# Drawing the band's marks on GpSimd after the first splits of queries and keys

**Profile.** One profiled execution on the slowest core, in us unless ns is written; L12 is line 12 of the kernel. 1 busy time (PEld: TensorE's weight loads), 2 busy tenths in 40 slices (PEclk: granted clock), 3 DMA queues, 4 the chain that ended last, 5 costly groups with the idle time before them and its releaser, 6 DMA issues.

```text
span 334.4 us, 9723 instructions; the slowest of 8 cores (326.0 to 334.4 us)
## 1 busy us (share of the span) xinstructions
PE 302.5 (90%) x3252; PEld 251.0 (75%) x3252; DVE 263.2 (79%) x623; ACT 188.3 (56%) x457; POOL 247.8 (74%) x496
## 2 busy tenths in 40 slices
PE   8858587979998889999989999999999998999993
PEld 3647465866887778988978887887888887888772
DVE  4797956887897778979879878897897887776774
ACT  2423635736766665874845765766657664556330
POOL 9945859968997877896874869977688796667221
PEclk9997979979999999999999999999999999999999
DMA  6777997555448644153475046728211141400001
GB/s 173 187 179 223 167 255 186 155 161 142 120 107 212 161 114 126 45 151 78 134 224 149 15 110 170 194 71 203 61 25 45 49 131 51 108 6 19 17 16 47
DMA packets 48728, 40.02 MB, mean 120 GB/s; under 512 B 6832, under 2 KB 46120, under 8 KB 48680
## 3 DMA queue, kind: packets, MB, share of 16 engines
q1 hardware_dynamic: 45224, 36.27, 41.7%
q10 hardware_dynamic: 3456, 3.15, 3.7%
HBM read 11.65 MB, written 2.10 MB: 41 GB/s over the span
## 4 chain that ended last, share of the span: by engine, by line
PE 55%; SPq 9%; issue 6%; POOL 4%; DMA 4%; DVE 4%; ACT 1%; POOLq 0%; DVEq 0%; ACTq 0%
PE bank_l L771 10%; PE bank_o L706 7%; PE bank_t L692 6%; PE bank_s L668 6%; PE bank_l L790 5%; SPq L464 4%; PE bank_l L734 3%; PE bank_o L715 3%; SPq L527 3%; PE bank_s L734 2%; PE bank_l L632 2%; PE bank_l L645 2%; PE bank_x L780 2%; DVE negmax L989 2%; DMA stack_q<-negmax_T 2%
## 5 line engine op out<-in xcount | busy, mean ns | idle before, releaser
L989 DVE TENSOR_REDUCE negmax<-bank_s 128x4 f32<-128x512 f32 x128 | 85.3, 682 | 16.6 <-PE bank_s L668 15.6
L906 ACT ACTIVATE probs<-bank_t 128x512 f32<-128x512 f32 x128 | 74.1, 600 | 25.6 <-PE bank_o L706 15.3
L1216 POOL TENSOR_SCALAR_AFFINE_SELECT probs<-probs 128x512 f32<-128x512 f32 x64 | 43.1, 686 | 11.7 <-ACT probs L906 11.0
L706 PE MATMUL bank_o<-probs,val 128*32 128x128 f32 x1024 | 37.6, 281 | 2.1 <-POOL probs L1216 1.2
L1221 POOL TENSOR_SCALAR_AFFINE_SELECT probs<-probs 128x256 f32<-128x256 f32 x64 | 27.1, 423 | 12.7 <-ACT probs L906 11.5
L706 PEld LDWEIGHTS bank_o<-probs,val 128*32 128x32 f32 x1024 | 25.8, 111 | 9.3 <-issue 5.0
L790 PE MATMUL bank_l<-wo_sb,hid 128*128 128x256 f32 x128 | 30.8, 384 | 0.7 <-ACT hid L954 0.7
L1240 POOL TENSOR_TENSOR rstd<-vareps,mhalf 128x1 f32<-128x1 f32 x48 | 28.0, 583 | 4.0
L632 PE MATMUL bank_l<-xT_hl,wqkv_hl 128*128 128x256 f32 x192 | 29.9, 301 | 0.5 <-POOL xT_hl L1266 0.5
L668 PE MATMUL bank_s<-stack_k,stack_q 124*128 124x128 bf16 x256 | 24.3, 225 | 5.4 <-DVE negmax L989 2.6
L668 PE MATMUL bank_s<-stack_ctx,stack_x 124*128 124x128 bf16 x256 | 24.4, 221 | 4.9 <-issue 1.8
(11 more groups left out here) (104 smaller groups left out, 741.1 us busy)
## 6 DMA issues: line engine op xcount, KB each, us to landing
stack_q<-part_q SPq DMA_DIRECT2D x48, 128.0 KB, 2.7
stack_ctx<-part_ctx SPq DMA_DIRECT2D x48, 128.0 KB, 3.1
stack_x<-part_x SPq DMA_DIRECT2D x96, 64.0 KB, 2.0
stack_k<-part_k SPq DMA_DIRECT2D x24, 128.0 KB, 2.5
stack_k<-part_k ACTq DMA_DIRECT2D x24, 128.0 KB, 3.2
xT_sb<-in_xT SPq DMA_DIRECT2D x8, 256.0 KB, 3.8
ctxT_sb<-in_ctxT SPq DMA_DIRECT2D x8, 256.0 KB, 3.3
ctxtok_sb<-in_ctx_tok SPq DMA_DIRECT2D x8, 256.0 KB, 3.5
```

The costliest lines, as they stand in the source:

```text
L706: mm = pe.matmul(bank_o[VW * a:VW * a + VW, u * P:(u + 1) * P], val[:, k % 4, HPU * u + a, :], probs[:, u, a, :], start=True, stop=True, t ...
L906: act.activation(probs[:, u].rearrange("p a n -> p (a n)"), bank_t[u % 2][:], ACT.Exp, scale=SCALE).then_inc(exped[i], 1)
L989: dve.tensor_reduce(negmax[i][:, HPU * u:HPU * (u + 1)], bank_s[u % 2][:].rearrange("p (a n) -> p a n", a=HPU), AX_X, ALU.max, negate=True ...
L1216: pool.affine_select(out=pr, in_=pr, compare_op=ALU.is_ge, fill=0.0, base=0, pattern=[[0, HPU], [-1, P]], channel_multiplier=1).then_inc(m ...
```

**Starting point.**

| | us |
|---|---|
| median of 3 runs | 337.36 (335.86 to 338.02) |
| profiled execution | 336.94 |
| its span on the slowest core (core 4) | 334.4 |
| spans of all cores | 326.0 to 334.4 |
| TensorE busy | 302.5 (90%) |
| VectorE busy | 263.2 (79%) |
| GpSimd busy | 247.8 (74%) |
| ScalarE busy | 188.3 (56%) |
| median from issue to landing, `stack_q<-part_q` | 2.7 |

**Task.**

```python
x = _layernorm(x + attn(x))        # 16 heads of 16: qkv = x @ w_qkv + b_qkv
#   scores = where(j >= i, q k^T / 4, -inf); softmax; @ v; @ w_out + b_out
x = _layernorm(x + xattn(x, ctx))  # scores = where(|i - j| > 64, -inf, x ctx^T / 4)
#   softmax; @ ctx; @ W_proj.T + b_proj
x = _layernorm(x + ffn(x))         # 8 experts of 64, the best 2 by x @ gate_w,
#   (silu(x @ Wu) * (x @ Wv)) @ Wo weighted by the softmax of the 2 logits
```

**Patch.**

`draw_band` had the turn 19 in GpSimd's plan; it now has 64.5. Of GpSimd's steps with turns between, `split_qk` of the first queries (50), `split_qk` of the first keys (56) and the second `xT_lower` (64) now come ahead of it; `split_ctx` of the first pair (66) comes right behind it, and then the first `split_maxima` (92). No other plan and no instruction differs.

```diff
 GPSIMD_PLAN = {
     ("draw_causal",): (2,),
     ("xT_lower",): (17, 64, 111, 233, 430, 704, 954, 1222),
-    ("draw_band",): (19,),
+    ("draw_band",): (64.5,),
     ("split_qk",): (50, 56, 102, 120, 182, 215, 315, 335, 516, 604, 921, 942, 1057, 1094, 1365, 1407),
     ("split_ctx",): (66, 160, 276, 731, 939, 1340, 1501, 1668),
```

**Outcome.** Run time went up by 1.7%.

The changed kernel took 343.40 us (median of 4 runs), the kernel before 337.69 us beside it: a ratio of 1.017, 95% interval 1.0112 to 1.0227. That is slower by 1.7%, or 5.7 us.

What follows compares the result with a forecast made beforehand. It took SyncE's fixed-order queue, held by the late context split, to delay TensorE, 90% busy over the span: 4 us late at the transposed scores, less 1.5 made up, leaves 2.5 us, so 339.8 us, range 336.8 to 343.2.

Steps and rivals of the forecast that it cites:

- the path: Start of kernel: late drawing ends the context split 6 us later; SyncE's queue passes this to first maxima, then transposed scores.
- I count 4: First transposed scores, begun at 35.09 before: 3 to 5 us later, taken as 4 as drawing may take 7 to 8 us.
- The start at 18.2: GpSimd's moved drawing, behind the second xT_hl, was to fill 18.2 to about 27.5 us.
- the early splits were clear of VectorE: First two GpSimd splits, free to run at about 13.6 us, with VectorE's copies of the marks out of their way.
- the 0.6 us of gain that was expected: GpSimd's second xT_hl, at 17.58 before, gains about 0.6 us, as ScalarE delivers its upper half at 16.98.
- about 1.5 us made up: TensorE's gaps up to about 60 us were to make up about 1.5 us of the 4, leaving 2.5 us.
- The way to a faster time: Early VectorE (first maxima some 3 us sooner) and GpSimd's used gaps outweigh the late queue: 335.5 us.
- The likeliest case, within 1%: Whole kernel's time within 1% of before: chance 0.56, against 0.38 for slower and 0.06 for faster by over 1%.

Runs made afterwards that it cites:

- the second set of runs of the change: The changed kernel as it is, run again on another chip beside the run that splits the context first: 343.10 us, ratio 1.0144 (1.0089 to 1.0199).

**Why the prediction was wrong.**

The main cause: GpSimd's drawing, put ahead of the first context split, held back the third part of the context by about 6 us. SyncE, which issues its DMAs in a fixed order, stood still in front of it, with the third xT and the first maxima behind. Lateness is told here by one instruction, ScalarE's copy of the transposed maxima, once per batch entry and attention, as the median of its start over the eight cores less that of the kernel before.

- With the context split put ahead of the drawing, and SyncE's load of the band's marks behind the first maxima, the drawing was later still, and the first maxima were split as late as in the changed kernel. But the queue no longer stood still, the second copy was 1.1 us late instead of 5.8, and the ratio to the kernel before was 1.0004 (0.9955 to 1.0053), where the change beside it had 1.0144 (1.0089 to 1.0199).
- With the kernel before and only its first context split late, the drawing early and the first maxima split on time, the second copy was 6.7 us late and the ratio was 1.017 (1.0056 to 1.0285). Nothing but SyncE's queue wanted that part so early: the first scores against the context came after 65 us.
- A third run bears the path out but not the time. With the changed kernel and SyncE's third part of the context, the marks and the second context load all behind the first maxima, the first copy was 0.5 us late instead of 4.6. The ratio stayed at 1.0169 (1.0052 to 1.0285), and the same order in the kernel before had 1.0065 (1.0013 to 1.0117). That order has a wait of its own in both, ScalarE's for the second context load (2.9 to 4.2 us, and 3.3 to 4.6); why the time stayed up is open.

Point by point:

- **The path was right, its times in part by luck.** The prediction led from the drawing over the late context split and the standing queue to the first maxima and the transposed scores. The issue of the first maxima moved from 30.77 to 36.64 us on the slowest cores, and 36.8 was predicted. But two errors met in that number: the drawing began some 3 us later than reckoned and took some 2 us less.
- **The step "I count 4" failed.** The 6 us reckoned at the queue were put at 3 to 5 us at the transposed scores and discounted to 4 for a shorter drawing. They arrived in full: the transposed scores moved by 6.16 us on the slowest cores and by 5.6 in the median, and the second copy of the maxima was 5.6 us late at 36 us. The drawing was shorter as supposed, with its memsets 7.2 to 7.4 us over the cores instead of the 9.5 read from one core before. It started with them at 20.1 to 21.6 us and not at 18.2, so the discount was used up.
- **The start at 18.2 failed**, and with it the view that the early splits were clear of VectorE. They ran beside VectorE's cast and subtraction for the value weights, which took 1.19 and 1.52 us instead of 0.42 and 0.69 on the core that the prediction was read from. TensorE's first values, ScalarE's second upper half of xT and GpSimd's second xT_hl wait for these in turn, and on that core xT_hl came at 19.85 instead of 17.58. That core had also been an early one: on four of the eight it had been at 20.0 to 20.4, and these gained. The median went from 19.35 to 18.84, about the 0.6 us of gain that was expected, but from a later start.
- **The step "about 1.5 us made up" failed.** The lateness did fall by 2 us, to 3.5 at 73 us. But it was back at 4.3 by 217 us and 5.1 at the last copy, and the slowest core's span grew by the full 5.7. In the second set of runs of the change it was 6.7 at the end. With only the context split late it was 3.1, at the same ratio. So the later part of the curve wanders by some microseconds between executions, and what moves it after 150 us no run here settles; the times show that nothing was made up in the end.
- **The wait behind the wait was missing.** The third xT load, 6 us late, kept ScalarE idle for 7.61 us, and the copy of the first maxima stands behind it in ScalarE's plan. TensorE then worked only 4.20 us between 30 and 40 us, at a granted clock of 0.51, its lower level, against 7.0 to 8.4 us at 0.83 to 1.00 before. The prediction had no term for the clock. How much of the 5.7 us the clock cost is not separated from the wait.
- **The way to a faster time did not open.** VectorE took its first maxima at 22.81 us instead of 24.05, 1.2 us sooner and not 3 (1.5 in the median), and then waited 3.87 us for the late split.

In the sum, the prediction had 4 less 1.5, or 2.5 us. The runs showed 5.6 us late at 36 us and 5.1 at the last copy, by the median over the cores, and 5.7 us in the time. The time came out only 0.2 us above the range given, and two of the four runs of the change lay inside it; what was wrong is the size, over twice the 2.5. The likeliest case, within 1%, was not the one that came.

**What to carry to other kernels.**

A filler step put into an engine's idle time is free only if no queue with a fixed order waits for what comes behind it: follow its first successor into the DMA queue and count all that the queue holds behind it. If the filler must go there, put it behind the step that feeds the queue and move the load that needs its own output back as well. Here the context split ahead of the drawing, and the load of the marks behind the first maxima, took the loss away (a ratio of 1.0004 instead of 1.0144), and gained nothing over the kernel before. Moving a step is not free by itself: the second context load put behind the first maxima made ScalarE wait for 2.9 to 4.2 us. In a pipeline as full as this one, reckon with a lateness at the start at its full size, and read start times from all cores before relying on one.

**What the runs showed of the hardware that was not expected.**

- VectorE and GpSimd slow each other, and how much hangs on which instructions meet. VectorE's cast and subtraction for the value weights (128x512, float32) took 0.41 to 0.57 and 0.69 us at their shortest. On four of the eight cores of the kernel before one of the two took 2.6 to 3.1 us, and in the changed kernel they took 1.19 and 1.52 us on all eight, beside GpSimd's splits. A copy of the marks took 1.22 us alone and 4.93 us beside three two-input instructions of GpSimd. The Trainium skill, GPSIMD Engine Reference, section 1 (Specifications), says that the two engines share the SBUF interfaces and contend when VectorE runs in a 2-port perf mode or with two SBUF inputs. The trace agrees for the subtraction, which has two inputs. The cast and the copy were slowed too; in which mode they ran no run here shows.
- The 24 selects of the drawing, 28x128 in bfloat16, took 9.17 us beside VectorE's splits of the weights and a copy of the marks, 8.02 us with two copies of the marks beside them, and 5.90 us with neither.
- TensorE sat idle from 26.93 to 36.07 us but for one short transpose, and the granted clock was 0.51 from 30 to 40 us and 0.84 in the next 10. Work that fell into the low stretch was slow: eight matmuls of the scores took 1.04 us at 36.07, and 0.61 us at 22.39.
